# Eight-core hybrid layer: the low-rank input of its recurrent stage on two engines, a new order of items, and an early fetch for the last pass

**Profile.** How to read it: one execution, slowest core, us unless ns; L and a number is a source line. 1 busy time by engine, 2 the same in 40 slices (tenths; PEclk the granted TensorE clock), 3 DMA queues, 4 the chain that set the end, 5 groups by cost and what they waited for, 6 DMA issues and landing times.

```text
span 2415.7 us, 43084 instructions; the slowest of 8 cores (2402.4 to 2415.7 us)
## 1 busy us (share of the span) xinstructions
PE 1770.4 (73%) x14656; PEld 995.9 (41%) x14810; DVE 1473.1 (61%) x2438; ACT 1022.7 (42%) x1560; POOL 843.9 (35%) x709
## 2 busy tenths in 40 slices
PE   4979999898556753577888878877888787567653
PEld 2434444444333321344554545544555555233310
DVE  4355747553265544677777777777777766367443
ACT  0057575757243411244445444444445454245200
POOL 1000000000121102367666666667666676311000
PEclk9989999998779875689999999999999999789765
DMA  9313323122499974301222111211221200399559
GB/s 205 60 36 99 112 80 119 67 71 88 108 218 212 207 123 108 122 19 45 71 71 71 62 57 50 71 62 53 71 71 62 71 27 27 106 226 225 129 159 328
DMA packets 92726, 251.72 MB, mean 104 GB/s; under 512 B 13249, under 2 KB 21569, under 8 KB 92516
## 3 DMA queue, kind: packets, MB, share of 16 engines
q1 hardware_dynamic: 52020, 179.06, 22.8%
q0 software_dynamic: 35888, 53.13, 14.9%
q10 hardware_dynamic: 4608, 16.78, 1.9%
HBM read 234.17 MB, written 67.90 MB: 125 GB/s over the span
## 4 chain that ended last, share of the span: by engine, by line
PE 50%; DVE 18%; issue 10%; DMA 8%; ACT 8%; POOL 4%; DVEq 1%; SPq 0%; ACTq 0%; POOLq 0%
PE bF L1794 9%; PE aF L412 6%; PE bF L1908 5%; PE aF L430 4%; ACT Wslot L487 3%; PE aO L445 3%; PE aS L464 3%; PE bF L1732 2%; PE bF L1804 2%; DMA out<-xout 2%; PE f_F L896 2%; PE bF L1780 2%; DVE b_Pb L2223 2%; ACT hfeat L2011 1%; DVE b_khf L2202 1%
## 5 line engine op out<-in xcount | busy, mean ns | idle before, releaser
L487 ACT ACTIVATE Wslot<-aS,cvals_s 128x1024 bf16<-128x1024 f32 (+3 forms) x384 | 327.2, 900 | 174.8 <-PE aS L464 174.0
L1697 POOL TENSOR_TENSOR xout<-b_m,b_hf 128x1024 bf16<-128x1024 bf16 x128 | 269.6, 2123 | 150.6 <-DVE b_m L2167 110.2
L1794 PE MATMUL bF<-xout,Wslot 128*128 128x256 bf16 x2048 | 252.2, 283 | 23.5 <-DVE xin L2136 10.0
L1794 PEld LDWEIGHTS bF<-xout,Wslot 128*128 128x128 bf16 x2048 | 202.2, 101 | 74.2 <-issue 43.0
L618 POOL TENSOR_SCALAR ave<-amv 128x1 f32<-128x1 f32 x32 | 8.3, 260 | 455.1 <-DVE amv L500 455.1
L2167 DVE TENSOR_TENSOR b_m<-bB,b_xx 128x1024 bf16<-128x1024 f32 x128 | 155.5, 1216 | 12.9 <-POOL xout L1697 8.8
L464 PE MATMUL aS<-aQf,aKf 64*128 64x512 bf16 (+3 forms) x768 | 131.9, 339 | 26.6 <-ACT Wslot L487 20.1
L445 PE MATMUL aO<-aVaug,Wslot 128*128 128x65 bf16 x2304 | 129.3, 198 | 25.3 <-DVE Wslot L552 24.8
L1908 PE MATMUL bF<-Wslot,b_ygT 128*128 128x512 bf16 x481 | 119.0, 390 | 16.4 <-DVE htok L2255 15.0
L445 PEld LDWEIGHTS aO<-aVaug,Wslot 128*128 128x128 bf16 x2304 | 91.1, 100 | 81.2 <-issue 69.5
L2011 ACT ACTIVATE hfeat<-bF 128x512 bf16<-128x512 f32 x128 | 76.0, 594 | 96.9 <-PE bF L1794 96.3
(11 more groups left out here) (302 smaller groups left out, 3857.3 us busy)
## 6 DMA issues: line engine op xcount, KB each, us to landing
xin<-x1d SPq DMA_DIRECT2D x64, 512.0 KB, 8.4
xin<-x3d SPq DMA_DIRECT2D x48, 512.0 KB, 9.1
xin<-x SPq DMA_DIRECT2D x32, 512.0 KB, 4.6
xout<-x SPq DMA_DIRECT2D x32, 512.0 KB, 4.4
x1d<-xout SPq DMA_DIRECT2D x32, 512.0 KB, 2.9
x2d<-xin SPq DMA_DIRECT2D x32, 512.0 KB, 5.5
xin<-x2d SPq DMA_DIRECT2D x32, 512.0 KB, 4.1
x3d<-xin SPq DMA_DIRECT2D x32, 512.0 KB, 3.0
```

The source lines that it names most:

```text
L487: e_ex.inc(a.activation(Pk[:, :, qo:512], psS[i % 2][:, :, 0:512 - qo], AF.Exp, bias=cvals[:, 1:2], scale=0.125), s)
L1697: return eng.tensor_tensor(dst, mm[:].rearrange("p (a o q) -> p a o q", a=2, o=2), hf[n % 2][:, 2 * s:2 * s + 2, :].unsqueeze(1).broadcast_to(
L1794: mm = t.matmul(ps[:, o * 256:(o + 1) * 256], w[:, dc, oc * 128:(oc + 1) * 128], mixb[:, sl, dc, :], start=(dc == 0), stop=(dc == NDC - 1))
```

**Starting point.**

| quantity | before |
|---|---|
| time, median of 3 runs | 2416.51 us (2414.18 to 2422.39) |
| profiled execution, its own time | 2417.27 us |
| profiled execution, span of the slowest core | 2415.7 us (cores: 2402.4 to 2415.7) |
| TensorE matmul busy | 1770.4 us, 73% of the span |
| VectorE busy | 1473.1 us, 61% |
| ScalarE busy | 1022.7 us, 42% |
| GpSimd busy | 843.9 us, 35% |

**Task.**

```python
x = x + attn_a(layernorm(x))
x = x + ffn(layernorm(x))
x = x + attn_b(layernorm(x))
x = x + ffn(layernorm(x))

def attn_b(x):                              # the recurrent stage
    xx = shift(x, 1) - x                    # token difference
    xxx = x + xx * maa_x                    # input of the low-rank mix
    lora = tanh(xxx @ maa_w1)               # 5 x 32 columns
    mw, mk, mv, mr, mg = einsum(lora, maa_w2)
    xw, xk, xv, xr, xg = x + xx * (maa_w + mw), ...   # likewise k, v, r, g
    r, k, v = xr @ Wr, xk @ Wk, xv @ Wv
    g = tanh(xg @ gate_w1) @ gate_w2
    w = exp(-exp(time_decay + tanh(xw @ decay_w1) @ decay_w2))
    y = scan(r, k, v, w, u)                 # state 64 x 64 in each of 16 heads
    return (headnorm(y) * ln_g + ln_b) * g @ Wo

def ffn(x):                                 # the slot network
    alpha = top8_softmax(route(x))          # 4096 tokens x 64 slots
    S = gru(slot_input(alpha, x), slots)    # small: 64 rows
    sv = layernorm(S + self_attention(S)) @ wvp + bvp
    return (alpha @ sv) @ wo + bo           # computed as alpha @ (sv @ wo + bo)
```

**Patch.** In the recurrent stage the low-rank input x + xx * maa_x, eight operations on VectorE with one scale per partition, becomes eight scalings on ScalarE (the new operation XA) and one addition on VectorE. The buffer of the transposed input gets one more column ahead of its 256 tokens, which ScalarE fills with the last token of the item before, so that the token difference is one GpSimd operation in place of two. The lists of all engines are put in a new order. In the second slot network the last pass gets a place of its own for 30 of its 32 tiles, in weight buffers whose last reader is through; these tiles are fetched during the chain of slot operations, and only the last two wait for a store.

```diff
             tau = fsb("tau", (1, 4), F32)
+            onesf = fsb("onesf", (1, 128), F32)
...
-            e_y = [ev(f"y{i}", range(i, 32, 8), 16) for i in range(8)]
-            e_st = [ev(f"st{i}", range(i, 32, 8), 16) for i in range(8)]
+
+
+            groups = [range(0, 4), range(4, 8), range(8, 12), range(12, 16),
+                      range(16, 20), range(20, 22), range(22, 26),
+                      range(26, 30), range(30, 31), range(31, 32)]
+            e_y = [ev(f"y{i}", g, 16) for i, g in enumerate(groups)]
+            grp = {t: i for i, g in enumerate(groups) for t in g}
+            fl = [w[:].rearrange("p a b -> p (a b)") for w in (*W[1:4], wv_, wvp_)]
+            f4 = [[w[:, 2048 * i:2048 * (i + 1)].bitcast(F32) for i in range(4)]
+                  for w in fl]
+            xs = (xt + f4[0] + f4[1] + f4[2]
+                  + [w0[:, 4096 + 2048 * i:6144 + 2048 * i].bitcast(F32)
+                     for i in range(2)] + f4[3] + f4[4] + xt[0:2])
+            e_s01 = [ev(f"s2_{i}", [i], 16) for i in range(2)]
+            e_st = ev("st0", range(2, 32), 16)
...
             for g in range(32):
                 p2v.wait_ge(a, (g, 1))
-                e_st[g % 8].inc(a.dma_start(out=x_out[g * 128:(g + 1) * 128, :],
-                                            in_=xt[g % 8]), g)
+                ins = a.dma_start(out=x_out[g * 128:(g + 1) * 128, :], in_=xs[g])
+                (e_s01[g] if g < 2 else e_st).inc(ins, g)
 
...
-                    x = xt[g % 8][:, h * 512:(h + 1) * 512]
+                    x = xs[g][:, h * 512:(h + 1) * 512]
                     p2v.inc(v.tensor_tensor(x, ps[:, 0:512], x, ALU.add), (g, h))
...
-            def ldy(g):
-                if g >= 8:
-                    e_st[g % 8].wait_ge(s_, g - 8)
-                e_y[g % 8].inc(s_.dma_start(out=xt[g % 8],
-                                            in_=x_in[g * 128:(g + 1) * 128, :]), g)
-
-            for g in range(8):
-                if first:
-                    break
-                if g < 4:
-                    d_["LN"].wait_ge(s_, ("LN", 28 + g))
-                ldy(g)
-            mvv.wait_ge(s_, "Sn")
-            for i, (dst, src) in enumerate(((lng, "flngc"), (lnb, "flnbc"))):
-                e_w["ln"].inc(s_.dma_start(out=dst, in_=dram[src][:, :]), i)
+            def ldy(gs):
+                for g in gs:
+                    e_y[grp[g]].inc(s_.dma_start(
+                        out=xs[g], in_=x_in[g * 128:(g + 1) * 128, :]), g)
+
+            def ldln():
+                mvv.wait_ge(s_, "Sn")
+                for i, (dst, src) in enumerate(((lng, "flngc"), (lnb, "flnbc"))):
+                    e_w["ln"].inc(s_.dma_start(out=dst, in_=dram[src][:, :]), i)
+
             if first:
+                ldln()
                 return
-            for g in range(8, 32):
-                ldy(g)
-            for i in range(8):
-                e_st[i].wait_ge(s_, 24 + i)
+            d_["LN"].wait_ge(s_, ("LN", 31))
+            ldy(groups[0])
+            ldy(groups[1])
+            for k in range(2):
+                mp.wait_ge(s_, ("gi", 2 * k + 1))
+                ldy(groups[2 + k])
+            mp.wait_ge(s_, ("gi", 5))
+            ldln()
+            ldy(groups[4])
+            mp.wait_ge(s_, "k")
+            ldy(groups[5])
+            mp.wait_ge(s_, "v1")
+            ldy(groups[6])
+            mp.wait_ge(s_, "sv")
+            ldy(groups[7])
+            for g in (30, 31):
+                e_s01[g - 30].wait_ge(s_, g - 30)
+                ldy(groups[g - 22])
+            e_st.wait_ge(s_, 31)
...
-        hf = [bsb(f"hf{i}", (128, 8, BL), BF16) for i in range(2)]
+        hfx = [bsb(f"hf{i}", (128, 8, BL + 1), BF16) for i in range(2)]
+        hf = [h[:, :, 1:BL + 1] for h in hfx]
...
-                    ("YT", c - 1), ("WO", c - 2, 1), ("W", c, 1), ("KT", c),
-                    ("V", n, 1, 0), ("WO", c - 1, 0), ("E", c), ("Y", c), ("LA", n + 1),
-                    ("WO", c - 1, 1), ("V", n, 1, 1), ("MX", n + 1, 0, 0), ("D", c + 1),
...
+                    ("WO", c - 2, 0), ("W", c, 1), ("WO", c - 2, 1), ("Y", c), ("E", c),
+                    ("WO", c - 1, 0), ("LA", n + 1), ("GW", n), ("MX", n + 1, 0, 0),
+                    ("MX", n + 1, 0, 1), ("D", c + 1), ("KT", c + 1), ("LB", n + 1),
+                    ("W", c + 1, 0), ("G", c, 0), ("G", c, 1), ("W", c + 1, 1),
+                    ("MX", n + 1, 0, 2), ("Y", c + 1), ("MX", n + 1, 0, 3),
+                    ("E", c + 1), ("WO", c - 1, 1), ("MX", n + 1, 1, 0),
...
-                    ("EX", c + 1, 2), ("EX", c + 1, 3), ("W", c, 1), ("SQ", c),
-                    ("SB", c + 1), ("W", c + 1, 0), ("RB", c + 1), ("MX", n + 1, 0, 1),
...
+                    ("MX", n, 1, 3), ("XA", n + 1), ("EX", c + 1, 1), ("MX", n, 2, 0),
+                    ("EX", c + 1, 2), ("SQ", c), ("EX", c + 1, 3), ("SB", c + 1),
+                    ("RB", c + 1), ("LA", n + 1), ("LN", c + 4), ("GW", n),
+                    ("KT", c + 1), ("LB", n + 1), ("MX", n, 2, 1), ("SQ", c + 1),
+                    ("MX", n + 1, 0, 0), ("DW", n + 1), ("MX", n + 1, 0, 1),
+                    ("SB", c + 2), ("W", c + 1, 1), ("MX", n + 1, 0, 2),
+                    ("K", n + 1, 0), ("W", c + 2, 0), ("W", c + 2, 1), ("PW", n + 1, 0),
+                    ("W", c + 3, 0), ("K", n + 1, 1), ("YT", c), ("K", n + 1, 2),
...
-                    ("WO", c - 2, 1), ("XXX", n + 1), ("W", c, 1), ("WO", c - 1, 0),
-                    ("SU", c), ("MU", c + 1), ("RD", c), ("WO", c - 1, 1),
...
+                    ("WO", c - 2, 1), ("XXX", n + 1), ("SU", c), ("RD", c),
+                    ("WO", c - 1, 0), ("MU", c + 1), ("MX", n + 1, 0, 0), ("D", c + 1),
                     ("MX", n + 1, 0, 1), ("YN", c), ("W", c + 1, 0), ("W", c + 1, 1),
-                    ("MX", n + 1, 0, 2), ("G", c, 0), ("MX", n + 1, 0, 3), ("G", c, 1),
...
                     p_["LT"].wait_ge(a, tok)
-                    ins = a.activation(
-                        hf[n % 2][:, :, c * 128:(c + 1) * 128],
-                        bank(tok)[:].bitcast(BF16).rearrange(
-                            "p (a q) -> p a q", q=128), AF.Identity)
+                    src = bank(tok)[:].bitcast(BF16).rearrange(
+                        "p (a q) -> p a q", q=128)
+                    if c == 1:
+
+                        a.activation(hfx[(n + 1) % 2][:, :, 0:1],
+                                     src[:, :, 127:128], AF.Identity)
+                    ins = a.activation(hf[n % 2][:, :, c * 128:(c + 1) * 128],
+                                       src, AF.Identity)
+                elif k == "XA":
+                    n = tok[1]
+                    g_["XX"].wait_ge(a, ("XX", n))
+                    if n > 0:
+                        p_["R"].wait_ge(a, ("R", n - 1, 3))
+                    for oc in range(NDC):
+                        ins = a.activation(mixb[:, 2, oc, :], xx[:, oc, :],
+                                           AF.Identity, scale=maax[:, oc:oc + 1])
...
                 elif k == "XXX":
                     n = tok[1]
-                    g_["XX"].wait_ge(v, ("XX", n))
                     a_["LT"].wait_ge(v, ("LT", 2 * n + 1))
-                    if n > 0:
-                        p_["R"].wait_ge(v, ("R", n - 1, 3))
-                    for oc in range(NDC):
-                        ins = v.scalar_tensor_tensor(
-                            mixb[:, 2, oc, :], xx[:, oc, :], maax[:, oc:oc + 1],
-                            hf[n % 2][:, oc, :], ALU.mult, ALU.add)
+                    a_["XA"].wait_ge(v, ("XA", n))
+                    ins = v.tensor_tensor(mixb[:, 2, :, :], mixb[:, 2, :, :],
+                                          hf[n % 2], ALU.add)
...
-                    h, hp = hf[n % 2], hf[(n + 1) % 2]
-                    gp.tensor_tensor(xx[:, :, 0:1], hp[:, :, BL - 1:BL],
-                                     h[:, :, 0:1], ALU.subtract)
-                    ins = gp.tensor_tensor(xx[:, :, 1:BL], h[:, :, 0:BL - 1],
-                                           h[:, :, 1:BL], ALU.subtract)
+                    h = hfx[n % 2]
+                    ins = gp.tensor_tensor(xx[:], h[:, :, 0:BL], h[:, :, 1:BL + 1],
...
```

More of the change, by code:

```diff
@@ L255, in build @@
     onesb = sb("onesb_s", (128, 72), BF16)
-    onesf = sb("onesf_s", (128, 144), F32)
     cvals = sb("cvals_s", (128, 8), F32)
@@ L270, in f @@
                              (maskB, "maskB"),
-                             (onesb, "onesb"), (onesf, "onesf"),
+                             (onesb, "onesb"),
                              (cvals, "cvals")):
@@ L843, in pe @@
                 pre_v.wait_ge(t, "tau")
-                pre_p.inc(t.matmul(psL[:, 0:1], onesf[0:1, 0:128], tau[0:1, 2:3],
+                pre_p.inc(t.matmul(psL[:, 0:1], onesf[:], tau[0:1, 2:3],
                                    start=True, stop=True), "sm")
@@ L1264, in dve @@
             for g in range(32):
-                e_y[g % 8].wait_ge(v, g)
```

(89 more changed lines are left out.)

**After the run.** The edit saved 4.1% of the run time.

The kernel takes 2319.3 us (median of 4 runs, 2318.28 to 2319.89) against 2416.55 us before: ratio 0.9594, 95% interval 0.9576 to 0.9611, 97 us less. The forecast was 59 us less. The profiled execution has a span of 2318.4 us on the slowest core (all cores 2309.5 to 2318.4). In some executions of these kernels the cores of a die run at a lower granted clock and the program takes longer; those are left out of every time and ratio here.

A forecast was written before the change was run, and what follows sets the result against it. It took the last pass to be held by transfers (DMA engines 97% busy, 327 GB/s) and no engine to be saturated in the recurrent stage: 2416.5 - 35 - 24 = 2357 us, 2322 to 2388 in 8 of 10 cases.

The forecast's parts named there:

- The last pass: Second slot network's last pass, held by transfers: 22 loads, 11.5 MB, leave it at 327 GB/s, 35 us off.
- The masking operation: Recurrent stage: TensorE waits for this VectorE operation, and the low-rank input's eight operations, 6.5 us per item, stand before it.
- the step that failed: Recurrent stage: VectorE loses some 5 us per item, of which 1.5 reach the end; over 16 items, 24 us.
- 6.5 us for the eight operations: Recurrent stage: the low-rank input costs VectorE eight operations of 0.81 us, 6.5 us per item.
- VectorE's relief: Recurrent stage: eight scalings go to ScalarE, 3.6 us; VectorE keeps one addition, about 1.35 us, and loses some 5 us per item.
- The other side: Recurrent stage: new order makes TensorE wait for ScalarE's added work, 3 us per item, 48 us, about 2430 us; slower 0.08.

**Why the prediction named the right places and missed the size.**

The main cause of the 97 us has two parts. Fetching the last pass early gave 38 us: that alone took the kernel to 2378 us (ratio 0.9843). The other 59 us come from the recurrent stage, where TensorE waits less, and one exchange in VectorE's list, the masking of the scores ahead of the low-rank input, is enough for 46 of them. On top of the early fetch, with the low-rank input whole on VectorE and everything else of the recurrent stage as before, it took the kernel to 2331 us (0.9652). What is left to the change's 0.9594 is 14 us (0.58% of 2416.5 us, rounded like the other parts) for the rest of the new order together with the split.

**The last pass.** The prediction took 35 us off: 22 loads leave a pass held by transfers at 327 GB/s, and the stores stay. Right in mechanism and size: 36.8 us in the traces, 38 us with this part alone.

**The masking operation.** The prediction saw that the eight low-rank operations stand in front of a masking operation for which TensorE waits, and drew nothing from it. It took the price of the item to be VectorE's time, 5 us relieved, and let 1.5 us of that reach the end, a share for which it gave no working: 24 us. This is the step that failed: it named the place, priced it on the wrong engine and so too low. The price was TensorE's: a wait of 2.69 us in nearly every item, and 1.33 us behind the wait a granted clock of 0.52, at which the low-rank product's 16 matmuls took 3.59 us instead of 1.91. With the exchange the idle time ahead of the chunk's output and of this product is 0.17 and 0.92 us, and the granted clock during the product 1.00. The two together give back 2.69 - 1.09 + 1.68 = 3.3 us, and the item went from 68.2 to 64.8 us. The recurrent stage gave 59 us in place of 24. The Trainium skill, in "TensorE: Matmul & The Clock Gate", section "HAM oscillation — how this bites in real kernels", describes a loop of matmuls with a wait for transfers in each round, after which the next round starts at the low clock again. This trace agrees in that the product behind the wait ran slow in each round, with a median of 421 ns before and 273 ns after for the same matmul; it differs in that the wait is for VectorE and shorter than in the section's example, and in that the first 1.33 us behind it still had the full clock.

In the whole change most items take the same 64.8 us, but the granted clock is no higher on the whole: the low-rank product is fast there and the eight matmuls behind it are slow (median 396 ns where it was 273), and the mean granted clock over whole items is 0.92 as with the early fetch alone, against 0.95 with the exchange. What the change took away is TensorE's idle time: 9.0 us per item, where the kernel with the early fetch alone has 12.5. So the exchange shows what the wait was worth; that the change earns its 59 us in the same way is not shown.

The prediction's 6.5 us for the eight operations is also too much: it adds up durations that overlap, and they kept VectorE busy for 5.95 us per item. Part of that was no work of theirs either, since of the stage's 128 the 99 that ran beside no GpSimd operation took 0.47 to 0.49 us each, and the other 29 took 1.31 to 2.34 us.

**VectorE's relief.** That it would pay by itself was the other half of the step. It added nothing to the exchange: with exchange and split in the old order the kernel took 2348 us, 17 us more than with the exchange alone. VectorE's one addition waits 3.3 us for ScalarE there, at the place where the scalings were put, but it does so in every item alike, and most items still take about 65 us. Four in a row take 68 us at a mean granted clock of 0.92 to 0.93, where most others have 0.97; what put the clock down in those is not shown. Other places in the old order, and the split without the exchange, were not tried. In the new order the split is needed: undone there, the kernel took 2411 us, because the new order puts the low-rank product at once behind the low-rank input, and TensorE waits 4.4 us per item for the eight operations and a state update queued behind them.

**The other side.** The prediction's strongest way to a slower kernel was a new order in which TensorE waits for ScalarE's added work, about 2430 us. It did not happen. The danger was real with another engine: the new arithmetic in the old order took 2421 us, because the single token difference on GpSimd ran beside a VectorE operation for which TensorE waits, which then took 4.08 us instead of 0.68. With the difference in two operations that loss was gone (2340 and 2345 us); in the new order one or two differences make no difference that shows (0.9594 and 0.9599).

**What stays open.** How the last 14 us divide. From the first low-rank product to the last chunk output the trace has 1080.6 us with the exchange and 1071.1 us with the whole change. The change gains at the two ends of the stage (84.1 us instead of 97.3 from the first product to the second, 68.9 instead of 75.8 from the last product to the last output) and loses in between (918.1 us instead of 907.5 for the 14 items). That was read from the traces and not tested.

**What to carry to other kernels.**

Ahead of moving work from one engine to another, look at what stands behind it in its own list: an exchange of two entries gave most of what the move was credited with. Price a wait of TensorE as its idle time plus what its next matmuls lose at the lower clock, and compare the same matmul's duration at several places of the trace; then look at the mean granted clock over a whole item, since the slow stretch can come back at other matmuls. A long GpSimd operation is a different neighbour for VectorE than two short ones, so merging operations can cost time on the engine beside it.

**What the runs showed of the hardware.**

In the old order with the new arithmetic, VectorE operations with two operands in SBUF and GpSimd operations took turns, one whole operation at a time: a multiplication of 0.68 us lasted 4.08 us beside a GpSimd subtraction of 4.58 us and ended 0.54 us after it, and with the subtraction in two parts it ran between them in 0.68 us. The Trainium skill, "SBUF — State Buffer", section "Who interferes with whom", says that a VectorE instruction with two SBUF inputs contends with a GpSimd instruction that reads SBUF; this trace agrees, with 4.08 us for 0.68. That the one that issues first keeps the other out for its whole length the section says of other VectorE instructions, those in a two-port mode; here it held for this multiplication too.

The GpSimd mix additions took 1.92 us (median of 128) where they had taken 2.12, though of these operations only the buffer that they read had changed, from rows of 256 to rows of 257 elements. Two kernels of the old order that differ in this buffer alone, its extra column and its indexing included, show the same, 2.12 and 1.92 us. With 258, and the tokens at an even start, they took 1.96 us (median of eight), and with 256 again, in the kernel with exchange and split in the old order, 2.13 us (median of eight). So the row pitch of 512 bytes (256 elements of 2 bytes) is what goes with the longer time. Only these three pitches were run; why it matters is not shown.
